# A transformer block on eight cores: side work of the cross attention in halves, zeros by DMA, two key splits on GpSimd

## The chip, the cores and the metric

The kernel runs on the 8 cores of one Trainium2 chip. Every core runs the same program on its own 128 of the 1024 tokens, with no traffic between cores. The metric is the device time in microseconds of the slowest core, lower is better.

## What is computed

Two blocks follow each other on 1024 tokens of 128 channels with 16 heads of 8. The first has self attention over the 1024 tokens (with modulation and a gate), cross attention over 6404 context rows, and an MLP; the second has cross attention over the same context, which is normalised first. All in float32:

```python
h = layer_norm(x) * (1.0 + scale_msa) + shift_msa
x = x + (mha(q, k, v of h) @ self_o_w + self_o_b) * gate_msa       # "own" below: 1024 keys
q = layer_norm(x, norm2_g, norm2_b) @ q_w + q_b
k, v = split(context @ kv_w + kv_b)                                # context: 6404 rows
x = x + mha(q, k, v) @ cross_o_w + cross_o_b                       # "cross"
x = x + mlp(modulated layer_norm(x)) * gate_mlp
q = ada_ln(x) @ Wq + bq;  k, v = split(ada_ln(context) @ Wkv + bkv)
x = x + attention(q, k, v) @ Wp + bp                               # "last"
```

Each core computes all keys and values itself, and the attention of its 128 tokens.

## The kernel before, in words

**Keys.** Keys are made in chunks of 512 context rows: 2 for own, 13 for cross, 13 for last. A chunk's keys are one float32 product on TensorE (`project_keys`, L980), taken out by ScalarE twice (`keys_out`, L560, in float32, and `first_part_out`, L569, rounded to bf16), and split into three bf16 parts whose sum is the float32 value: subtract, cast, subtract. The split is done by VectorE (`split_keys`, L775, lines 771 to 773) for the chunks computed early, and by GpSimd (`split`, L509, lines 515 to 519) for the chunks "beside", which are computed while another attention runs. ScalarE may take out a chunk's keys only when the chunk two before it is split (L565). The parts are stored in DRAM, by SP (L371) or, for cross, by GpSimd's queue (L527), in the order of the chunks. Chunk values are four products of 128 rows (`project_values`, L994) and one activation (L586).

**The ring.** Pairs of heads (8 pairs) are the unit of attention. For each pair SP loads the stored parts of that pair's keys into one of four ring slots (`load_pair`, L374): six loads of 16 rows each, 51 rows per head half with three rows of ones above (`load_ones`, L401, after `rows_cleared`). Own pair 4 goes into slot 0 when own pair 0 is scored, and so on. The ring tiles `keys0` to `keys3` are 128 partitions by 6528 bf16 columns. Rows 51 to 63 and 115 to 127 hold no keys, but cross pairs 0 and 1 (and last ones) score with zero-padded queries of all 128 rows (`padded_queries`), so these rows have to be zero by then. Before, GpSimd clears all of each slot in `PIECES` = 8 memsets, 32 in all (L500 to L504), right after the own tokens are normalised; the columns beyond 6404 are cleared again later (`pads_zeroed`).

**The start.** TensorE, ScalarE and VectorE make own keys, own queries and values, then the keys and values of cross chunks 0 to 6 (`EARLY` = 7), then own attention begins. SP's queue holds in order: stores of own keys, a part of the transposed context, for each of pairs 0 to 3 the ones and the pair's keys, another part of the transposed context, the late weights, two loads of natural context rows for `last` (`load_nat`, L360), then own pairs 4 to 7 and the cross pairs. A DMA on one queue is issued when the wait ahead of it is over; queue order is the order of the program.

**Attention.** A batch is 4 tiles of 128 keys of a pair: own has 2 batches per pair, cross and last 13. In batch g TensorE scores batch g+1 (L1087), scores "events" for the maxima of the pair after next (L1070, each 512 keys of one head of a pair; VectorE reduces it at L806, two PSUM banks in turn), does the side work that `BESIDE` lists for g, and sums values with the exponentials of g (L1107, after ScalarE's L622). Side work of the cross attention is for the last attention: chunks 2 to 12 (11 chunks), one chunk every `STEP` = 8 batches, with `turn` at batch 11 of its count, `keys` at 13 (`KEYS_AT`), the second activation (`part`) at 14 and `values` at 17 (`VALUES_AT`). In the cross attention ScalarE does the side entries one batch later than TensorE. All beside products share PSUM bank `X_BANK`, so values wait until keys are out (L997). `finish` (L1111) turns the sums of two pairs, L1118.

## Time and profile before

| | |
|---|---|
| median of 3 runs | 499.8 us (498.52, 500.21, 499.8) |
| profiled execution | 498.41 us |
| its span, slowest core (core 1) | 496.6 us, cores 486.5 to 496.6 |
| PE (TensorE matmul) busy | 435.5 us, 88% |
| DVE (VectorE) | 363.0 us, 73% |
| ACT (ScalarE) | 304.7 us, 61% |
| POOL (GpSimd) | 125.0 us, 25% |
| chain that ended last | PE 61%, DVE 27%, issue 4%, ACT 4%, POOL 2%, DMA 2% |
| own attention begins (first maxima) | 50.5 us |
| cross attention, maxima of its first pair | from 115 us |
| last attention, maxima of its first pair | from 324 us |

The span runs from the first to the last instruction of a core. L12 is line 12 of the kernel. SP is the engine that only issues DMAs; SPq marks its queue. PEld is the load of weights. Times of matmuls are modelled at their ends, so they overlap a little. "The granted clock" is the TensorE clock that the chip allowed, 1.00 being 2.4 GHz.

### The profile page before, as it was taken

The page shows a single profiled execution, that of the slowest core. Times are in us where ns is not written, and L with a number is a line of the kernel's source. Part 1 is how long each engine was busy: PE and PEld are TensorE (multiplying, and loading weights), DVE is VectorE, ACT ScalarE, POOL GpSimd, SP SyncE. Part 2 cuts the span into 40 slices and gives each one's busy share as a digit, 9 for nine tenths or more (in the row PEclk, how much of TensorE's full clock was granted, in tenths as well). Part 3 has the DMA queues.
Part 4 walks back from the last instruction along what each step waited for, and adds up shares of the span by engine and source line. Part 5 has one row for each costly group of instructions (what it writes and reads, how often), then busy time and mean ns, then how long its engine had stood idle before and what let it go on. Part 6 is the DMA issues. An engine that isn't in the chain of part 4 may idle for free.

```text
span 496.6 us, 11481 instructions; the slowest of 8 cores (486.5 to 496.6 us)
## 1 busy us (share of the span) xinstructions
PE 435.5 (88%) x4644; PEld 207.6 (42%) x4644; DVE 363.0 (73%) x870; ACT 304.7 (61%) x385; POOL 125.0 (25%) x172
## 2 busy tenths in 40 slices
PE   5767699878999999999999898887999999999885
PEld 5455254334434444444444443432344444444432
DVE  5768758727999888888888700397999999999801
ACT  1627156633447878787877788222467777677684
POOL 3933054570422434444444321000000000000000
PEclk9879569999999999999999989997999999999989
DMA  7358954994305564828111106993052562400000
GB/s 199 114 155 172 230 132 110 167 218 81 106 2 89 89 119 88 128 83 141 33 44 34 34 33 95 137 140 46 1 83 47 74 98 44 62 2 3 1 1 7
DMA packets 16685, 42.72 MB, mean 86 GB/s; under 512 B 3756, under 2 KB 10032, under 8 KB 14944
## 3 DMA queue, kind: packets, MB, share of 16 engines
q1 hardware_dynamic: 15224, 37.06, 39.8%
q0 software_dynamic: 1408, 4.92, 3.6%
q8 instruction: 37, 0.61, 0.6%
q14 instruction: 16, 0.13, 0.1%
HBM read 31.28 MB, written 10.69 MB: 85 GB/s over the span
## 4 chain that ended last, share of the span: by engine, by line
PE 61%; DVE 27%; issue 4%; ACT 4%; POOL 2%; DMA 2%; SPq 0%; POOLq 0%; DVEq 0%; ACTq 0%
PE ps L1107 20%; DVE max_part L806 18%; PE ps L1070 16%; PE ps L1087 10%; PE ps L991 5%; PE ps L1001 4%; ACT probs L622 2%; DVE kp L772 2%; PE ps L973 2%; DMA w<-in_w 2%; PE ps L1118 1%; DVE kp L773 1%; DVE kr L771 1%; PE ps L1032 1%; PE ps L1008 1%
## 5 line engine op out<-in xcount | busy, mean ns | idle before, releaser
L806 DVE TENSOR_REDUCE max_part<-ps 128x1 f32<-128x512 f32 (+2 forms) x422 | 279.4, 698 | 44.8 <-PE ps L1070 41.4
L622 ACT ACTIVATE probs<-ps 128x1024 f32<-128x1024 f32 (+1 forms) x224 | 224.7, 1009 | 104.1 <-PE ps L1087 103.2
L1107 PE MATMUL ps<-probs,last_values 128*17 128x256 f32 x816 | 67.0, 395 | 2.2 <-ACT probs L622 1.6
L1107 PE MATMUL ps<-probs,cross_values 128*17 128x256 f32 x816 | 65.7, 387 | 1.4 <-ACT probs L622 1.3
L1087 PE MATMUL ps<-cross_queries,keys 51*128 51x128 bf16 x816 | 62.4, 220 | 0.2 <-DVE cross_queries L800 0.2
L1070 PE MATMUL ps<-keys,last_queries 51*128 51x512 bf16 (+1 forms) x156 | 57.3, 377 | 2.1 <-DVE max_part L806 2.0
L1070 PE MATMUL ps<-keys,cross_queries 51*128 51x512 bf16 (+1 forms) x156 | 53.9, 375 | 5.8 <-DVE max_part L806 2.3
L1087 PE MATMUL ps<-last_queries,keys 51*128 51x128 bf16 x816 | 54.0, 221 | 0.5 <-DVE last_queries L800 0.5
L471 POOL TENSOR_TENSOR rstd<-mv,minus_half 128x4 f32<-128x4 f32 (+2 forms) x19 | 17.3, 912 | 106.7 <-DVE mv L726 106.7
L1087 PEld LDWEIGHTS ps<-cross_queries,keys 51*128 51x128 bf16 x816 | 38.3, 94 | 10.6 <-issue 8.9
L1087 PEld LDWEIGHTS ps<-last_queries,keys 51*128 51x128 bf16 x816 | 36.4, 95 | 12.8 <-issue 9.8
L1070 PE MATMUL ps<-keys,padded_queries 128*128 128x512 bf16 (+1 forms) x104 | 35.9, 391 | 5.5 <-DVE max_part L806 3.1
L858 DVE TENSOR_REDUCE num<-ps 128x16 f32<-128x64 f32 x24 | 4.2, 215 | 48.4 <-PE ps L1118 48.4
L515 POOL TENSOR_TENSOR kr<-kf,kp 128x512 f32<-128x512 f32 (+1 forms) x19 | 21.0, 1104 | 60.6 <-ACT kp L574 60.6
L1070 PEld LDWEIGHTS ps<-keys,cross_queries 51*128 51x128 bf16 x156 | 14.5, 93 | 46.0 <-issue 23.6
L566 ACT ACTIVATE kf<-ps,cols 128x512 f32<-128x512 f32 (+1 forms) x28 | 18.9, 674 | 21.0 <-PE ps L991 19.2
L1070 PEld LDWEIGHTS ps<-keys,last_queries 51*128 51x128 bf16 x156 | 14.5, 93 | 39.6 <-DVE max_part L806 32.8
L1008 PE MATMUL ps<-place,ident 128*128 128x512 bf16 x94 | 26.0, 381 | 1.2 <-DVE max_part L806 0.7
L1107 PEld LDWEIGHTS ps<-probs,last_values 128*17 128x17 f32 x816 | 14.0, 96 | 24.1 <-issue 17.2
L1107 PEld LDWEIGHTS ps<-probs,cross_values 128*17 128x17 f32 x816 | 14.0, 95 | 22.4 <-issue 12.9
L519 POOL TENSOR_TENSOR kp<-kr,kp 128x512 bf16<-128x512 f32 (+1 forms) x19 | 21.0, 1105 | 1.5
L1070 PEld LDWEIGHTS ps<-keys,padded_queries 128*128 128x128 bf16 x104 | 9.6, 97 | 27.9 <-DVE max_part L806 19.5
(140 smaller groups left out, 478.8 us busy)
## 6 DMA issues: line engine op xcount, KB each, us to landing
keys<-last_k_parts SPq DMA_DIRECT2D x48, 200.1 KB, 9.1
keys<-cross_k_parts SPq DMA_DIRECT2D x24, 200.1 KB, 7.2
cross_k_parts<-kp POOLq DMA_DIRECT2D x12, 384.0 KB, 10.7
last_k_parts<-kp SPq DMA_DIRECT2D x12, 384.0 KB, 2.9
keys<-cross_k_parts SPq DMA_DIRECT2D x24, 160.0 KB, 12.5
nat<-in_ctx SPq DMA_DIRECT2D x12, 256.0 KB, 2.9
keys<-own_k_parts SPq DMA_DIRECT2D x48, 32.0 KB, 3.8
last_values<-in_ctx_t SPq DMA_DIRECT2D x1, 1024.0 KB, 7.9
```

Of the source, the lines that this page charges most:

```text
L471: nc.gpsimd.tensor_tensor(rstd[:, slot, 0:tiles], mv[:, slot, 0:tiles, 1], minus_half[:, 0:tiles], ALU.pow).then_inc(sem("roots"), 1)
L515: nc.gpsimd.tensor_tensor(kr[:, i, r], kf[:, i, r], parts(0), ALU.subtract).then_inc(sem("pool_split"), 1)
L519: nc.gpsimd.tensor_tensor(parts(2), kr[:, i, r], parts(1), ALU.subtract).then_inc(split_done(c)[0], 1)
L566: nc.scalar.activation(kf[:, c.index % 2, 0:c.rows], ps[:, banks(c)[1], 0:c.rows], ACT.Identity, bias=KEYS[c.at.name][1])
L622: nc.scalar.activation(probs[:, g % 2, :, 0:n, :].rearrange("p s t q -> p s (t q)"), src, ACT.Exp, scale=SCALE).then_inc(sem(f"{at.name}_e ...
L806: nc.vector.tensor_reduce(max_part[:, p % 2, half, k:k + 1], src.rearrange("p b n -> p (b n)"), AX_X, ALU.max).then_inc(sem(f"{at.name}_ma ...
L991: nc.tensor.matmul(ps[:, banks(c)[1], 0:c.rows], KEYS[c.at.name][0], source(c)[:, 0:c.rows], start=True, stop=True).then_inc(sem("keyed"), 1)
L1001: last = nc.tensor.matmul(ps[0:r, banks(c)[2], t * P:(t + 1) * P], source(c)[:, t * P:t * P + r], VALUES[c.at.name], start=True, stop=True)
L1008: nc.tensor.matmul(ps[:, M_BANK + 1, :], ident16[:, :], place[:, 0:2, 0:2, :].rearrange("p s j r -> p s (j r)"), start=True, stop=True)
L1070: last = nc.tensor.matmul(ps[:, bank + k, 0:width], q, ring[n % SLOTS][rows, at.ring_at + c0:at.ring_at + c0 + width], start=True, stop=True)
L1087: last = nc.tensor.matmul(ps[:, S_BANK + 2 * (g % 2) + half, n * P:(n + 1) * P], keys[rows_of(half), at.ring_at + t * P:at.ring_at + (t + ...
L1107: last = nc.tensor.matmul(ps[32 * n:32 * n + VW, O_BANK, 0:2 * P], values[at.name][:, t, p, :], probs[:, g % 2, :, n, :], start=(t < TILES ...
```

## The change

Three things change.

1. **Zeros by DMA.** The 32 memsets of the ring and SP's wait for them are gone. An input `zeros` of 13 x 6404 bf16 (as 3202 float32) is added, and SP loads it into rows 51 to 63 and 115 to 127 of each slot, 8 loads, after the natural context and before own pair 4. TensorE waits for them before cross pair 0's first maxima.
2. **Early cross chunks 2 and 5** (the third and sixth) are split by GpSimd instead of VectorE. GpSimd does such a split in its loop over the cross chunks, before it stores that chunk.
3. **Side work in halves.** In the cross attention TensorE does the first 256 columns of a chunk's keys at batch 13 and the rest at 14, the first two tiles of its values at 16 and the others at 17 (before, all at 13 and at 17). ScalarE's first activation of keys moves from 13 to 14, next to the second. The first half of the values waits for it. `finish` stays where it was.

```diff
+SPLIT_THERE = (2, 5)
-PIECES = 8
-STEP, TURN_AT, KEYS_AT, VALUES_AT = 8, 11, 13, 17
+STEP, TURN_AT, KEYS_AT, VALUES_AT = 8, 11, 13, 16
@@ side work of the cross attention
-        BESIDE["cross"][g + KEYS_AT].append(("keys", c, 0))
+        BESIDE["cross"][g + KEYS_AT].append(("first keys", c, 0))
+        BESIDE["cross"][g + KEYS_AT + 1].append(("keys", c, 1))
         BESIDE["cross"][g + KEYS_AT + 1].append(("part", c, 0))
-        BESIDE["cross"][g + VALUES_AT].append(("values", c, 0))
+        BESIDE["cross"][g + VALUES_AT].append(("first values", c, 0))
+        BESIDE["cross"][g + VALUES_AT + 1].append(("values", c, 1))
...
-        g += -(g - VALUES_AT - 1) % STEP
+        g += -(g - VALUES_AT - 2) % STEP
@@ who splits
+        by_gpsimd = lambda c: c.beside or c in [chunks["cross"][k] for k in SPLIT_THERE]
...
-            if c.beside:
-                return sem("keys_split_beside"), sum(d.beside for d in all_chunks[:c.index + 1])
-            return sem("keys_split"), c.index + 1
+            if by_gpsimd(c):
+                return sem("keys_split_beside"), sum(by_gpsimd(d) for d in all_chunks[:c.index + 1])
+            return sem("keys_split"), sum(not by_gpsimd(d) for d in all_chunks[:c.index + 1])
@@ SP
             def load_ones(i):
-                sp.wait_ge(sem("rows_cleared"), 1 + (i + 1) * PIECES)
...
             for c in chunks["last"][:HEAD]:
                 load_nat(c)
+            for r in ring:
+                for first in (ROWS_USED, HALF + ROWS_USED):
+                    sp.dma_start(r[first:first + HALF - ROWS_USED, 0:CTX].bitcast(F32), a["zeros"]).then_inc(sem("rows_zeroed"), 16)
             for p in range(SLOTS, PAIRS):
                 load_pair(OWN, p)
@@ GpSimd
-            wide_cols = CTX_TILES * P // PIECES
-            for i, r in enumerate(ring):
-                for k in range(PIECES):
-                    nc.gpsimd.memset(r[:, k * wide_cols:(k + 1) * wide_cols].bitcast(F32), 0.0
-                                     ).then_inc(sem("rows_cleared"), 1)
-                if i == 0:
-                    ones_and_zeros(pool, CROSS, 4)
+            ones_and_zeros(pool, CROSS, 4)
...
-                if c.beside:
+                if by_gpsimd(c):
                     split(c)
@@ VectorE
-                split_keys(c)
+                if not by_gpsimd(c):
+                    split_keys(c)
@@ TensorE
-            def project_keys(c):
+            def project_keys(c, parts=(0, 1)):
...
-                nc.tensor.matmul(ps[:, banks(c)[1], 0:c.rows], KEYS[c.at.name][0], source(c)[:, 0:c.rows],
-                                 start=True, stop=True).then_inc(sem("keyed"), 1)
+                first = 0 if 0 in parts else min(2 * P, c.rows)
+                end = c.rows if 1 in parts else min(2 * P, c.rows)
+                product = nc.tensor.matmul(ps[:, banks(c)[1], first:end], KEYS[c.at.name][0], source(c)[:, first:end],
+                                           start=True, stop=True)
+                if 1 in parts:
+                    product.then_inc(sem("keyed"), 1)
...
-                if c.beside:
+                if c.beside and 0 in parts:
                     pe.wait_ge(sem("keys_out"), c.index + 1)
...
+                    if t // 2 in parts:
...
                     if at is CROSS and p == 0:
                         pe.wait_ge(sem("pads_zeroed"), SLOTS)
+                        pe.wait_ge(sem("rows_zeroed"), 16 * 2 * SLOTS)
```

## Rows read from the trace of the kernel before

**Rows 1.** Spans of the cores, with the mean granted TensorE clock.
```profile
core 1: 496.6 us, clock 0.947
...
core 4: 486.5 us, clock 0.964
```

**Rows 2.** Timeline, core 1: start us, us, engine, line, operation [idle before <-releaser].
```profile
18.70 9.10 POOL L503 MEMSET keys<- 128x408 f32 x24
...
19.45 8.62 DVE L772 CAST kp<-kr 128x512 bf16<-128x512 f32 x1
...
50.49 2.35 DVE L806 TENSOR_REDUCE max_part<-ps 128x1 f32<-128x1024 f32 x2
```

**Rows 3.** Timeline, core 4, the same steps, and a wait of ScalarE.
```profile
18.00 0.68 DVE L772 CAST kp<-kr 128x512 bf16<-128x512 f32 x1
...
33.47 0.69 ACT L566 ACTIVATE kf<-ps,cols 128x512 f32<-128x512 f32 x1 [1.56 <-DVE kp L773]
...
39.33 2.35 DVE L806 TENSOR_REDUCE max_part<-ps 128x1 f32<-128x1024 f32 x2
```

**Rows 4.** Timeline, core 4, TensorE: first maxima of own pair 4, first finish.
```profile
62.10 0.58 PE L1070 MATMUL ps<-keys,own_queries 51*128 51x512 bf16 x1 [3.38 <-issue]
...
71.57 0.66 PE L1118 MATMUL ps<-ident,sums 128*128 128x128 f32 x4
```

**Rows 5.** DMA issues, core 4: natural context; pair 4's last load: KB, us to landing.
```profile
nat<-in_ctx SPq DMA_DIRECT2D x2, 256.0 KB, 21.4
...
keys<-own_k_parts SPq DMA_DIRECT2D x1, 32.0 KB, 11.7
```

**Rows 6.** Timeline, core 4, SP's queue.
```profile
37.91 1.50 SPq L364 DMA_DIRECT2D nat<-in_ctx  x2
```

**Rows 7.** Windows, core 4: busy us (x count) per engine, then granted clock, DMA share, GB/s.
```profile
26.00:30.00 4.00, 4.00 (x23) 2.79 (x22) 2.40 (x8) 3.35 (x6) 3.33 (x7) 1.00 0.44 146
...
62.00:66.00 4.00, 3.90 (x20) 1.45 (x20) 1.38 (x2) 0.38 (x1) 0.00 (x0) 0.51 0.28 92
```

**Rows 8.** Timeline, core 1, TensorE: the same two steps as in rows 4.
```profile
73.20 0.39 PE L1070 MATMUL ps<-keys,own_queries 51*128 51x512 bf16 x1
...
80.05 0.66 PE L1118 MATMUL ps<-ident,sums 128*128 128x128 f32 x4
```

**Rows 9.** Timeline, core 1, VectorE in the cross attention, after values and keys.
```profile
208.75 0.69 DVE L806 TENSOR_REDUCE max_part<-ps 128x1 f32<-128x512 f32 x1 [0.87 <-PE ps L1070]
...
215.70 0.69 DVE L806 TENSOR_REDUCE max_part<-ps 128x1 f32<-128x512 f32 x1 [0.74 <-PE ps L1070]
```

**Rows 10.** Groups by line: GpSimd's subtraction: count, busy us, mean ns, idle before.
```profile
L515 POOL TENSOR_TENSOR kr<-kf,kp 128x512 f32<-128x512 f32 (+1 forms) x19 | 21.0, 1104 | 60.6 <-ACT kp L574 60.6
```

**Rows 11.** Timeline, core 1, SP's queue: a store of last keys, loads of last pairs.
```profile
207.11 0.38 SPq L371 DMA_DIRECT2D last_k_parts<-kp  x1
...
302.82 11.12 SPq L388 DMA_DIRECT2D keys<-last_k_parts  x24
```

**Rows 12.** DMA issues, core 1, about 207.1 and 313.0 to 313.9: KB, us to landing.
```profile
last_k_parts<-kp SPq DMA_DIRECT2D x1, 384.0 KB, 6.6
...
keys<-last_k_parts SPq DMA_DIRECT2D x3, 200.1 KB, 27.1
```

**Rows 13.** DMA issues of the whole span, core 1: stores of last keys, median landing.
```profile
last_k_parts<-kp SPq DMA_DIRECT2D x12, 384.0 KB, 2.9
```

**Rows 14.** Windows, core 1, while the transposed context and small loads run.
```profile
34.00:38.00 4.00, 4.00 (x31) 3.46 (x30) 1.81 (x3) 1.96 (x4) 0.25 (x1) 0.99 0.93 322
```

**Rows 15.** Chain that ended last, core 1: start us, us, what.
```profile
97.03 0.65 PE ps L991 x2
...
199.42 1.05 PE ps L991 x2
...
206.75 1.09 PE ps L1001 x8
...
210.49 0.58 PE ps L973 x4
```

More of the change, by code:

```diff
@@ L990, in project_keys, with project_values @@
                     pe.wait_ge(sem("keys_out"), c.index - 1)
-                nc.tensor.matmul(ps[:, banks(c)[1], 0:c.rows], KEYS[c.at.name][0], source(c)[:, 0:c.rows],
-                                 start=True, stop=True).then_inc(sem("keyed"), 1)
-            def project_values(c):
-                if c.beside:
+                first = 0 if 0 in parts else min(2 * P, c.rows)
[4 more added lines that the diff above has]
+                    product.then_inc(sem("keyed"), 1)
+            def project_values(c, parts=(0, 1)):
+                if c.beside and 0 in parts:
                     pe.wait_ge(sem("keys_out"), c.index + 1)
-                elif c.index >= 2:
+                elif c.index >= 2 and not c.beside:
                     pe.wait_ge(sem("values_out"), c.index - 1)
                 for t, r in enumerate(c.tiles):
-                    last = nc.tensor.matmul(ps[0:r, banks(c)[2], t * P:(t + 1) * P], source(c)[:, t * P:t * P + r],
-                                            VALUES[c.at.name], start=True, stop=True)
-                last.then_inc(sem("valued"), 1)
+                    if t // 2 in parts:
+                        last = nc.tensor.matmul(ps[0:r, banks(c)[2], t * P:(t + 1) * P], source(c)[:, t * P:t * P + r],
+                                                VALUES[c.at.name], start=True, stop=True)
+                if 1 in parts:
+                    last.then_inc(sem("valued"), 1)
             def keep_busy(at, where):
@@ L1172, in attend @@
                             turn_rows(c)
+                        elif what == "first keys":
+                            project_keys(c, (0,))
                         elif what == "keys":
-                            project_keys(c)
+                            project_keys(c, (1,) if at is CROSS else (0, 1))
+                        elif what == "first values":
+                            project_values(c, (0,))
                         elif what == "values":
-                            project_values(c)
+                            project_values(c, (1,) if at is CROSS else (0, 1))
                             made = c.index + 1
@@ L1287 @@
     shared = {
-        "x_all": x.reshape(-1, P, P).transpose(1, 0, 2), "w": w, "cols": cols, "rows": rows, "place": place, "ones": ones, "ctx_t": context.T,
+        "zeros": np.zeros((HALF - ROWS_USED, CTX // 2), np.float32), "x_all": x.reshape(-1, P, P).transpose(1, 0, 2), "w": w, "cols": cols, "rows": rows, "place": place, "ones": ones, "ctx_t": context.T,
         "ctx": context[:whole].reshape(-1, P, P).transpose(1, 0, 2), "ctx_rest": context[whole:],
```

## The prediction

> **What bounds the kernel now.** I read four views in this order. First the spans of the cores: the time is that of the slowest core, and core 4 is 10.1 us shorter than core 1 with the same program [rows 1]. So something happens to one and not to the other, and the second view, the timeline of the first 50 us, says what. On core 1 VectorE's cast of the second own key chunk lasts 8.62 us, all the while that GpSimd runs its last 24 memsets of ring pieces [rows 2]; on core 4 the same cast gets in between them and takes 0.68 us. From the start of that cast to VectorE's first reduce of own maxima core 1 needs 50.49 - 19.45 = 31.04 us, core 4 39.33 - 18.00 = 21.33 us [rows 2, 3]. The other six cores' traces show the 8.62 us too, so core 1 stands for seven. Core 4 is therefore a run of the kernel without the stall, in the same execution.
>
> Third, what core 4 made of that. It is 9.71 us ahead when own attention begins, and then TensorE stands for 3.38 us before the first maxima of own pair 4 [rows 4]. The last load of that pair was issued at 50.3 and took 11.7 us, so it landed at 62.0, where TensorE goes on; the wait is a DMA. Ahead of it in SP's queue are the transposed context, the weights and the two loads of natural context, issued at 37.9 and landed 21.4 us later, at 59.3 [rows 5, 6]. After the wait TensorE's granted clock is 0.51, near the lower level of 1.2 GHz [rows 7], and from the first pair-4 maxima to the first turned sums core 4 needs 71.57 - 62.10 = 9.47 us where core 1, at the full 2.4 GHz there, needs 80.05 - 73.20 = 6.85 us [rows 4, 8]. From the cast to that mark core 4 took 53.57 us and core 1 60.60 us: of 9.7 us gained, 7.0 are left. So what ends last in this stage without the stall is the load of pair 4.
>
> Fourth, the cross attention. Its chain goes between TensorE and VectorE's maxima. After each side step of TensorE (keys or values of a later chunk) VectorE stands idle for 0.87 us (values) or 0.74 us (keys) [rows 9], once each per chunk; there are 11 such chunks. Elsewhere in a period VectorE is the later one.
>
> **Memsets out, SP's wait on them out.** 32 memsets go, all off the path but for the stall they cause. With them gone every core has core 4's start: -9.7 us at the first own maxima. SP's loads of ones need no wait now; on core 4 they waited for nothing, so this adds nothing. GpSimd's first two stores of cross keys go out 2 to 4 us sooner than on core 4, into a stretch where the DMA engines were busy for 0.44 of the time [rows 7]: they take up to (1 - 0.44) x 4 = 2.2 us of transfer out of the queue that later backs up.
>
> **Third and sixth early chunk to GpSimd.** ScalarE waited 1.56 us for a split of VectorE on core 4 [rows 3]. On GpSimd a split is two subtractions of 1.10 us [rows 10] and a cast, by my estimate 3 us in all. The third chunk's split runs beside VectorE's modulation work, the sixth's beside the seventh's on VectorE; behind GpSimd's work only its own stores are queued. Following the waits from chunk to chunk I get VectorE done 1.3 us sooner. Bounds: -1.6 us, ScalarE's whole wait, and, if a cast of VectorE is held by a subtraction of GpSimd, +1.1. None of it reaches the sum, since pair 4's load is later anyway.
>
> **Zeros by DMA.** Eight loads of 13 rows x 12,808 bytes, 1.33 MB, are put in SP's queue between the natural context and own pairs 4 to 7. TensorE's wait for them, before cross pair 0, is some 35 us later and free. Their issue, eight at 0.46 us (24 such took 11.12 us [rows 11]), ends before pair 0 is scored. What costs is the queue. Loads into few partitions are slow: 24 loads of 16 rows (200.1 KB each), issued from 302.8 to 313.9 with nothing else to move, have their last landing 27.1 us after 313.5, at 340.6, which is 1.56 us each [rows 11, 12]. And what is issued behind waits: a store of 384 KB issued at 207.1, behind the six narrow loads of a cross pair, landed in 6.6 us where the median is 2.9 [rows 12, 13]. Bounds for the zeros: below, the rate of wide loads, 322 GB/s [rows 14], so 4.1 us; above, 8 x 1.56 = 12.5 us; by bytes (13 rows for 16) 10.2 us. They have the form of the narrow loads, so I take 10.6 us.
>
> The Trainium skill, page "SBUF — State Buffer", section "Door 1: The DMA port swizzle (why `[64,N]` ≈ `[32,N]`)", says that a load's rate depends on how many SBUF ports its partitions reach, and gives 104 GB/s for 16 neighbouring partitions; by it the zeros would take 12.8 us and the sum would be 2.2 us higher. The narrow rows above, 200.1 KB in 1.56 us or 128 GB/s, agree in kind.
>
> Now the mark: natural context lands at 59.3 - 2.2 = 57.1 in core 4's time; zeros 10.6; pair 4's six small loads 1.0: 68.7. TensorE wants them at 62.10 - 3.38 - 1.3 = 57.4, so it stands 11 us and its clock falls as on core 4: +9.47 gives 78.2, and core 1 is 19.45 - 18.00 = 1.45 us later: 79.7, against 80.05 now. **Start: -0.4 us.** Bounds: with wide-rate zeros 79.7 - 6.5 = 73.2, -6.9 us; with 12.5 us of zeros and no slack used 83.8, +3.8 us. The rest up to the cross attention only moves along.
>
> **Cross side work in halves.** Same multiplies, the same 11 chunks, one matmul more each. A half of the keys costs more than half: 260 columns 0.65 us, 512 columns 1.05 us [rows 15], 0.64 for 256, so two halves are 0.23 us longer. A half of the values is 0.58, as four transposes of that width are, against 1.09 for all [rows 15]. TensorE's slack against VectorE is 1.09 - 0.87 = 0.22 us (values), 1.05 - 0.74 = 0.31 us (keys). In halves: values first 0.58 - 0.22 = 0.36; the second follows with no bank wait between and with a row statistic for VectorE beside it, and I take 0.11 (between 0 and 0.36); together 0.47 for 0.87, -0.40. Keys: 0.64 - 0.31 = 0.33, then 0.41 with no statistic (between 0.33 and 0.64): 0.74 for 0.74, nothing. Against it: ScalarE now does the keys' two activations (0.69 us each at most [rows 3]) behind each other between two exponentials, and the first values, one step sooner, wait for the second of them; behind that wait on TensorE are the sums and the next scores. I take 0.2 us for it, between 0 and 0.7 (one activation). Per chunk -0.2, x 11: **cross: -2.2 us**, between -4.4 and +3.3.
>
> **Sum.** -0.4 - 2.2 = -2.6 us: the profiled execution goes from 498.4 (span 496.6, 1.8 around it) to 495.8. The three runs had a median of 499.8, 1.4 above the profiled one, so I forecast 499.8 - 2.6 = 497.2 us.
>
> **Rivals.**
> (A) *The zeros don't hold pair 4 back*: they move at the wide rate, or pair 4 overtakes them. For it: the narrow loads were timed alone, and between wide ones and GpSimd's stores theirs may be time that the 16 engines had to spare. Against: the store behind the narrow loads. Then the start gives -6.9, the whole -9.1: 490.7 us.
> (B) *The zeros' queue costs more than the stall did*, the slower side. One mechanism: SP's queue holds zeros ahead of own pair 4, at 1.56 us each and with no slack used, so pair 4 lands at 59.3 + 12.5 + 1.0 = 72.8 in core 4's time; the start is +3.8, and with nothing from the halves the time is 503.6 us. It decides from where pair 4 lands later than about 69 in core 4's time (70.6 in core 1's). The Trainium skill's port rule above points this way; by its 12.8 us the whole is 499.4 us.
> (C) *ScalarE's pair of activations stalls TensorE in each cross period* at 0.7 us for 11 chunks: cross +3.3, whole +2.9, 502.7 us. For: ScalarE and TensorE pass work to each other in every batch. Against: ScalarE waits for scores in nearly all of them.
> (D) *The stall stays*, since GpSimd's splits now meet VectorE's casts: each can hold one for 1.1 us, not for 8.6, as the next GpSimd step waits for a semaphore. The Trainium skill, same page, section "Who interferes with whom", calls the shared port pair an exclusive lock, held for an instruction; the trace shows a hold over 24 memsets [rows 2], longer than that rule gives. I give (D) 2 in 100; the zeros would still stand ahead of pair 4, so I put it where B is, 503.6 us.
>
> **How the numbers follow.** The forecast case (start -3 to +1.5, cross -3.5 to 0; 494 to 500.5) has 0.50, A 0.24, B 0.16, C 0.08, D 0.02. Some 0.3% (1.5 us) is what a measurement can tell from no change. Faster by more: all of A and 0.24 of the forecast case, 0.48. Within: 0.23 of it, 0.05 from B and C, 0.28. Slower: 0.24. A range of 491.0 to 502.5 leaves out the lower half of A's spread (0.12) and the far ends of B, C and D (0.08).
>
> **What would show it.** In the changed kernel: no VectorE cast over 1.2 us before 30 us; first own reduce near 39.5 on core 1 (right for the stall and the splits). Then TensorE idle for about 11 us before own pair 4's first maxima, the DMA share at 1 with low GB/s in that stretch, and the first turned sums near 79.7: right for the zeros. If they come at 73, A holds and the forecast fails; at 84, B. In the cross attention VectorE's two idle gaps of 0.87 and 0.74 should become four of 0.1 to 0.45, and a period of eight batches shorten by 0.2 us; a wait of TensorE for ScalarE's activation before the first values would mean C. The forecast fails most easily on one number, the time that eight 13-row loads take.

## The result, and the profile after

The changed kernel is slower: its median is 503.4 us, that of the kernel before 498.8 us, measured side by side. The ratio is 1.0101, with a 95% interval of 1.0071 to 1.0132, so about 5 us are lost where 2.6 were to be won. The forecast of 497.2 us and its range (up to 502.5) missed, and the sign too. The time is near that of rival B (503.6 us).

The profiled execution took 505.4 us. The spans of its cores (answering to [rows 1]):

```profile
core 0: 502.8 us, clock 0.939
core 1: 495.3 us, clock 0.958
core 2: 499.1 us, clock 0.945
core 3: 494.0 us, clock 0.945
core 4: 503.6 us, clock 0.938
core 5: 493.3 us, clock 0.959
core 6: 500.3 us, clock 0.942
core 7: 496.1 us, clock 0.955
```

Core 1, which was among the slowest before with 496.6 us, has become 1.3 us faster. Core 4, the fastest before with 486.5 us, is now the slowest. Cores 0, 2, 4 and 6 are the long ones, and each has a short neighbour. In the other eight executions of this kernel the slowest core is another one (6, 6, 5, 3, 7, 7, 0 and 2), so which cores are the long ones changes from one execution to the next. That some are long is the first thing to explain.

The stall is gone, as meant. The timeline of core 1 up to its own first reduce shows no VectorE step near the 8.62 us of [rows 2]; the longest stand beside GpSimd's splits of the third chunk (the first line) and of the sixth (start us, us, engine, line, operation):

```profile
31.11 1.26 DVE L772 CAST kp<-kr 128x512 bf16<-128x512 f32 x1
...
36.45 1.16 POOL L515 TENSOR_TENSOR kr<-kf,kp 128x512 f32<-128x512 f32 x1
36.77 1.40 DVE L771 TENSOR_TENSOR kr<-kf,kp 128x512 f32<-128x512 f32 x1 [1.40 <-ACT kp L574]
...
38.72 1.21 POOL L519 TENSOR_TENSOR kp<-kr,kp 128x512 bf16<-128x512 f32 x1
38.95 1.52 DVE L773 TENSOR_TENSOR kp<-kr,kp 128x512 bf16<-128x512 f32 x1
...
40.40 1.21 DVE L806 TENSOR_REDUCE max_part<-ps 128x1 f32<-128x1024 f32 x1
```

No cast of VectorE before 41 us is longer than 1.27 us on any of the eight cores. Own attention starts at 39.7 to 41.2 on all eight cores, 10 us earlier than 50.49 on core 1 before. What became of it stands in TensorE's timeline. On core 1 the answers to [rows 4, 8]:

```profile
70.70 0.58 PE L1078 MATMUL ps<-keys,own_queries 51*128 51x512 bf16 x1 [11.42 <-issue]
...
79.35 0.66 PE L1126 MATMUL ps<-ident,sums 128*128 128x128 f32 x4
```

and on core 4:

```profile
58.72 0.58 PE L1078 MATMUL ps<-keys,own_queries 51*128 51x512 bf16 x1 [3.05 <-issue]
74.36 0.58 PE L1078 MATMUL ps<-keys,own_queries 51*128 51x512 bf16 x1 [7.54 <-issue]
85.86 1.11 PE L1126 MATMUL ps<-ident,sums 128*128 128x128 f32 x4
```

Core 1 waits once, 11.4 us for own pair 4, and comes to its first turned sums at 79.35; forecast were 11 us and 79.7. Core 4 waits for pair 3 too, although that was issued before the zeros, goes on with pair 4 only at 74.4, and is at the same mark at 85.86. SP's queue says when things were issued, on core 1 and then on core 4:

```profile
38.77 0.92 SPq L368 DMA_DIRECT2D nat<-in_ctx  x2
39.73 4.01 SPq L422 DMA_DIRECT2D keys<-in_zeros  x8
48.93 8.99 SPq L392 DMA_DIRECT2D keys<-own_k_parts  x12
```

```profile
39.24 1.23 SPq L368 DMA_DIRECT2D nat<-in_ctx  x2
40.51 3.69 SPq L422 DMA_DIRECT2D keys<-in_zeros  x8
```

The two cores issue natural context within 0.5 us of each other, and it lands 21.5 us later on core 1 (at 60.3) and 28.6 us later on core 4 (at 67.8). The DMA issues of core 1 and of core 4 (KB, us to landing; answering to [rows 5]):

```profile
nat<-in_ctx SPq DMA_DIRECT2D x2, 256.0 KB, 21.5
```

```profile
nat<-in_ctx SPq DMA_DIRECT2D x2, 256.0 KB, 28.6
```

The windows of core 4 (columns as in [rows 7]) show the price in TensorE's clock. The granted clock is 0.50, the 1.2 GHz level, from 42 to 54, before the two waits shown above. It has come up to 0.84 at 54 to 58, goes down to 0.59 after the wait for pair 3, and is 0.50 again from 70 to 86, through the wait for pair 4 and the 12 us of work behind it:

```profile
42.00:46.00 4.00, 2.14 (x6) 0.52 (x6) 3.04 (x12) 0.00 (x0) 0.00 (x0) 0.50 1.03 141
...
54.00:58.00 4.00, 1.67 (x8) 1.47 (x8) 1.15 (x7) 1.51 (x2) 2.51 (x3) 0.84 1.00 185
58.00:62.00 4.00, 3.29 (x19) 1.46 (x20) 1.39 (x2) 0.38 (x1) 0.00 (x0) 0.59 0.90 227
...
70.00:74.00 4.00, 0.00 (x0) 0.00 (x0) 0.00 (x0) 0.00 (x0) 0.00 (x0) 0.50 0.18 61
74.00:78.00 4.00, 3.64 (x20) 1.46 (x20) 1.38 (x2) 0.38 (x1) 0.00 (x0) 0.50 0.03 6
...
82.00:86.00 4.00, 4.00 (x26) 2.25 (x26) 2.11 (x8) 1.93 (x4) 2.05 (x3) 0.50 0.26 91
```

At 42 to 46 the DMA share is 1.03 at only 141 GB/s: the engines are full, the bytes are few. Behind the first turned sums the two kernels differ by little. First turned sums, before and after, by core, and the middle of the eight:

```
core            0     1     2     3     4     5     6     7    middle
before       76.5  80.1  76.4  75.9  71.6  77.7  80.1  77.1   76.8
after        85.3  79.4  83.4  77.6  85.9  78.7  84.6  80.5   81.9
```

The slowest core went from 80.1 to 85.9. That is 5.8 of the 7.0 us between the two profiled executions. The cross stage, from TensorE's turn of the own heads (L1197, L1185 before) to that of the cross heads, has a middle of 204.2 us against 204.3 before.

### The profile page after: what moved, and what is told of

It reads as the page before. It is cut to its first block, busy times and chain, and to the rows that moved or that the text cites. A ratio compares the mean times of both kernels' runs of the same rounds, so it can differ in the third digit from the quotient of the medians.

```text
span 503.6 us, 11502 instructions; the slowest of 8 cores (493.3 to 503.6 us)
## 1 busy us (share of the span) xinstructions
PE 440.3 (87%) x4666; PEld 212.0 (42%) x4666; DVE 354.6 (70%) x864; ACT 302.5 (60%) x385; POOL 119.7 (24%) x146
## 4 chain that ended last, share of the span: by engine, by line
PE 61%; DVE 20%; issue 6%; DMA 5%; ACT 3%; POOL 2%; SPq 2%; POOLq 0%; DVEq 0%; ACTq 0%
PE ps L1115 21%; DVE max_part L806 15%; PE ps L1078 15%; PE ps L1095 11%; PE ps L994 5%; PE ps L1007 4%; DMA keys<-own_k_parts 3%; ACT probs L622 2%; PE ps L974 2%; SPq L392 2%; PE ps L1015 1%; PE ps L1126 1%; DMA nat<-in_x_all 1%; DMA own_k_parts<-kp 1%; DVE stats L713 1%
## 5 line engine op out<-in xcount | busy, mean ns | idle before, releaser
L1115 PE MATMUL ps<-probs,last_values 128*17 128x256 f32 x816 | 65.5, 387 | 2.2 <-ACT probs L622 1.6
L1095 PE MATMUL ps<-cross_queries,keys 51*128 51x128 bf16 x816 | 59.7, 218 | 0.2 <-DVE cross_queries L800 0.2
L1078 PE MATMUL ps<-keys,cross_queries 51*128 51x512 bf16 (+1 forms) x156 | 52.1, 374 | 4.6 <-DVE max_part L806 1.8
L515 POOL TENSOR_TENSOR kr<-kf,kp 128x512 f32<-128x512 f32 (+1 forms) x21 | 23.3, 1110 | 80.6 <-ACT kp L574 80.6
L1015 PE MATMUL ps<-place,ident 128*128 128x512 bf16 x94 | 27.6, 400 | 1.2 <-DVE max_part L806 0.8
L1078 PE MATMUL ps<-keys,own_queries 51*128 51x512 bf16 x32 | 15.8, 526 | 14.2 <-issue 10.6
L519 POOL TENSOR_TENSOR kp<-kr,kp 128x512 bf16<-128x512 f32 (+1 forms) x21 | 23.8, 1134 | 1.7
## 6 DMA issues: line engine op xcount, KB each, us to landing
keys<-cross_k_parts SPq DMA_DIRECT2D x24, 160.0 KB, 11.6
```

What stands on the lines that cost most here:

```text
L515: nc.gpsimd.tensor_tensor(kr[:, i, r], kf[:, i, r], parts(0), ALU.subtract).then_inc(sem("pool_split"), 1)
L519: nc.gpsimd.tensor_tensor(parts(2), kr[:, i, r], parts(1), ALU.subtract).then_inc(split_done(c)[0], 1)
L1015: nc.tensor.matmul(ps[:, M_BANK + 1, :], ident16[:, :], place[:, 0:2, 0:2, :].rearrange("p s j r -> p s (j r)"), start=True, stop=True)
L1078: last = nc.tensor.matmul(ps[:, bank + k, 0:width], q, ring[n % SLOTS][rows, at.ring_at + c0:at.ring_at + c0 + width], start=True, stop=True)
L1095: last = nc.tensor.matmul(ps[:, S_BANK + 2 * (g % 2) + half, n * P:(n + 1) * P], keys[rows_of(half), at.ring_at + t * P:at.ring_at + (t + ...
L1115: last = nc.tensor.matmul(ps[32 * n:32 * n + VW, O_BANK, 0:2 * P], values[at.name][:, t, p, :], probs[:, g % 2, :, n, :], start=(t < TILES ...
```

## The experiments

Two kinds of kernel follow: the changed kernel with one thing undone or moved, and the kernel before with one thing done. Ratios are all to the kernel before, which ran beside each group, and 0.1% is 0.5 us. Most ratios are known to 0.3%, so a difference of two of them is known to some 0.45%, 2.3 us.

### What stands ahead of pair 4

**Zeros behind.** The loads of zeros moved below own pairs 4 to 7:

```diff
-            for r in ring:  # eight loads of zeros
-                ...
             for p in range(SLOTS, PAIRS):
                 load_pair(OWN, p)
+            for r in ring:  # eight loads of zeros
+                ...
```

> The changed kernel, with its eight loads of zeros issued behind own pairs 4 to 7 and not ahead of them. Theory (the zeros hold pair 4 back by their own 10 us): on the odd cores, where natural context landed at 60.6, pair 4 lands at about 62 and not at 70.7, TensorE waits about 3 us for it and not 11.4, and the first turned sums come at 71 to 73; on cores 0, 4 and 6, where natural context itself landed at 68, pair 4 lands at 69 to 70 and the first turned sums come near 80, if the zeros are only one of two causes there. The whole is then 496 to 498 us. If the zeros are also what made the loads ahead of them slow on those cores, all cores are alike and the whole is 493 to 495 us, ratio to the kernel before 0.99. Rival (the backlog is from the stores and loads ahead, the zeros are hidden): first turned sums stay at 79 to 86 and the whole at 503.

494.9 us, ratio 0.9914 (0.9881 to 0.9946). The zeros in that place cost 1.9%, 9.3 us. This is the time of the second case, in which the zeros also slow what stands ahead of them. Its reason holds in part: natural context lands 3 to 9 us sooner than in the changed kernel on cores 0, 4 and 6, but some 4 us later on cores 1, 3 and 5. The first turned sums come at 74.0 to 78.0 on seven cores, and at 66.4 on core 6. The wait of core 4 for pair 4 is halved, and not gone (timeline of TensorE, this kernel):

```profile
66.54 0.58 PE L1078 MATMUL ps<-keys,own_queries 51*128 51x512 bf16 x1 [3.64 <-issue]
```

**Half of them ahead.** Four loads ahead (`ring[:2]`), four behind (`ring[2:]`).

> The changed kernel with four of its eight loads of zeros ahead of own pairs 4 to 7 and four behind. All eight ahead cost 503.4 us, none ahead 494.9. Theory (each load ahead costs its own time in the queue, 8.5 / 8 = 1.1 us): 499 us, ratio 1.000. Rival (there is a point from which zeros hold pair 4, below it they are hidden): near 495. Rival (any zeros in that stretch upset the transfers of the neighbouring core): near 503.

500.5 us, ratio 1.0012 (0.9981 to 1.0042), in the middle. None, four, eight ahead: 0.9914, 1.0012, 1.0101. Each load costs 1.2 us, with no point below which it is hidden.

**Twice as many loads of half the width.**

```diff
-                    sp.dma_start(r[first:first + HALF - ROWS_USED, 0:CTX].bitcast(F32), a["zeros"])...
+                    for part in (slice(0, CTX // 2), slice(CTX // 2, CTX)):
+                        sp.dma_start(r[first:first + HALF - ROWS_USED, part].bitcast(F32), a["zeros"][...])...
```

> The changed kernel with each load of zeros cut into two of half the width: 16 loads, the same bytes, in the same place in SP's queue. If their price goes by byte or by engine time, nothing changes: ratio 1.010. If it goes by load (1.1 us each), it doubles: 1.027, 512 us.

502.9 us, ratio 1.0067 (1.0038 to 1.0095). The price doesn't go by the load.

**In ScalarE's queue.** The zeros leave SP's queue, and ScalarE issues them with `nc.scalar.dma_start` as it enters own attention, when it has nothing to do.

> The changed kernel with the same eight loads of zeros, at about the same moment (38 to 41 us), issued by ScalarE in its own queue, so that they no longer stand ahead of pair 4 in SP's. Theory (it is the order in SP's queue that holds pair 4): pair 4 passes them, first turned sums as with the zeros behind (74 to 78), 494 to 496 us. Rival (it is the time of the DMA engines, whichever queue the zeros are in): pair 4 lands as late as with the zeros in SP's queue, 502 to 504 us. In between, if the engines serve the two queues in turn: pair 4 is held by part of the zeros, 498 to 500 us.

499.9 us, ratio 1.0005 (0.998 to 1.0029): the case in between. Pair 4 no longer stands behind the zeros, but the loads that stood ahead of them now share the engines with them. The DMA issues of core 1 in this kernel:

```profile
keys<-in_zeros ACTq DMA_DIRECT2D x8, 162.6 KB
...
nat<-in_ctx SPq DMA_DIRECT2D x2, 256.0 KB, 28.3
```

Natural context took 21.5 us on this core with the zeros behind it in the same queue, and 28.3 with them beside it; in the middle of the eight cores it is 23.1 and 28.7. Another queue avoids the order and keeps the load on the engines; the two halves of the price are about equal (0.0096 of 0.0187 is given back by leaving the queue, the rest only by moving the bytes in time).

**Weights behind too.** The other thing ahead that own attention doesn't need, the rest of the weights (960 KB, used at the own heads, at 91 to 96 us in this kernel):

```diff
             load_ctx_t(3)
-            sp.dma_start(w[:, W_EARLY:, :], ...).then_inc(sem("w_loaded"), 16)
             for c in chunks["last"][:HEAD]:
                 load_nat(c)
             for p in range(SLOTS, PAIRS):
                 load_pair(OWN, p)
+            sp.dma_start(w[:, W_EARLY:, :], ...).then_inc(sem("w_loaded"), 16)
+            for r in ring:  # eight loads of zeros
+                ...
```

> The changed kernel with the zeros and the rest of the weights (960 KB) issued behind own pairs 4 to 7. Theory (what stands ahead of pair 4 in the queue sets its landing, each transfer by its own time): 960 KB at the 230 to 320 GB/s of wide loads is 3 to 4 us less ahead of pair 4 than in the kernel with the zeros alone behind: TensorE hardly waits, its clock stays up, first turned sums at 68 to 70 on the odd cores, whole 491 to 493 us, ratio 0.985. Rival (GpSimd's stores of cross keys share the engines and set the landing): no better than with the zeros alone behind.

487.2 us, ratio 0.9784 (0.9744 to 0.9823), 16 us below the changed kernel and 2.2% below the kernel before. It is 4 us less than the theory's lowest: the weights weigh more in the queue than their bytes at the rate of wide loads, 3 to 4 us. Core 4 of this kernel, SP's queue, and TensorE at pair 4 and at the first turned sums:

```profile
49.59 20.97 SPq L392 DMA_DIRECT2D keys<-own_k_parts  x24
70.62 0.41 SPq L421 DMA_DIRECT2D w<-in_w  x1
71.08 4.69 SPq L424 DMA_DIRECT2D keys<-in_zeros  x8
```

```profile
60.63 0.37 PE L1078 MATMUL ps<-keys,own_queries 51*128 51x512 bf16 x1 [0.22 <-issue]
...
67.45 0.66 PE L1126 MATMUL ps<-ident,sums 128*128 128x128 f32 x4
```

No wait is left on most cores, the clock stays up from 54 on, and the first turned sums come at 65.5 to 70.7; the middle and the slowest core are both 9.4 us ahead of the kernel before:

```profile
54.00:58.00 4.00, 4.00 (x39) 2.00 (x39) 2.83 (x10) 2.29 (x4) 2.65 (x4) 1.00 0.36 104
58.00:62.00 4.00, 3.58 (x43) 1.95 (x35) 3.27 (x12) 3.23 (x6) 2.92 (x3) 1.00 0.51 137
```

**Weights behind, zeros ahead.** The changed kernel with only the load of the weights moved.

> The changed kernel with the rest of the weights (960 KB) behind own pairs 4 to 7 and the zeros (1.33 MB) still ahead. Theory (whatever stands ahead of pair 4 costs its time; with the zeros behind, moving the weights too gave 1.3%): 1.010 - 0.013 = 0.997, 497 us. Rival (the narrow zeros are the whole of it, the wide weights pass beside them): 1.008 to 1.010.

500.1 us, ratio 1.0006 (0.9979 to 1.0033), above the theory's 497 and clear of the rival. With the weights out of the way the zeros ahead (1.33 MB) cost 1.0006 - 0.9784 = 2.2%, 11 us; with the zeros behind, the weights ahead (0.98 MB) cost 0.9914 - 0.9784 = 1.3%, 6.5 us, and with the zeros ahead too, 1.0101 - 1.0006 = 0.95%, 4.7 us. So zeros aren't alone in this: with no stall, both loads cost time ahead of pair 4. The narrow zeros cost 7.0 to 8.3 us per MB in the pairs of kernels here, and the wide weights 4.2 to 6.6 (the 4.2 by the table of stall and queue below).

**Natural context behind pair 5.** The kernel above with zeros and weights behind, and the two loads of natural context moved below pair 5.

> The kernel with zeros and weights behind own pairs 4 to 7 (487.24 us), with the two loads of natural context (512 KB) behind own pair 5. Theory (no pair waits any more on most cores; VectorE first needs natural context well after 65): within 1 us of 487.2, at best 486, since only one core in eight still waited 1.6 us. Rival (natural context now comes late for VectorE's statistics, which TensorE's turns wait for): 488 to 490.

487.4 us, ratio 0.9756 (0.9723 to 0.9789), the same as without it. No pair waits for the queue any more, so there is nothing to win by shortening it.

### The stall and the queue

**The stall gone, and nothing else.** The kernel before with the memsets out and the zeros behind own pairs 4 to 7; no splits by GpSimd, no halves:

```diff
-            wide_cols = CTX_TILES * P // PIECES
-            for i, r in enumerate(ring):
-                ...
-                    nc.gpsimd.memset(r[:, ...].bitcast(F32), 0.0).then_inc(sem("rows_cleared"), 1)
+            ones_and_zeros(pool, CROSS, 4)
```

> The kernel before with one thing of the change: the 32 memsets and their waits are out and the zeros come by DMA, but behind own pairs 4 to 7, so that they hold no pair back. No splits by GpSimd, no halves. The prediction took core 4 of the kernel before as the model of this kernel: 7.0 us of the 9.7 are left at the first turned sums, so 492 to 493 us, ratio 0.986. Theory now (core 4 had its transfers 10 us before the other cores; when all eight start early their transfers fall together, natural context lands at 60 to 68 and not at 57 to 59, and the load of pair 4 takes back nearly the whole): first own reduce near 39 to 41, first turned sums at 73 to 78 on most cores, with two groups of cores some 5 us apart, whole 498 to 500 us, ratio 0.998 to 1.003.

494.1 us, ratio 0.9915 (0.9881 to 0.9948). First turned sums at 70.3 to 74.4, a middle of 72.1: near that of core 4 in the kernel before (71.6), as the prediction wanted it. So the theory that the load of pair 4 takes back nearly the whole is refuted. But the middle before was 76.8, so the gain is 4.7 us there, and 4.2 in the time, where the prediction had read 7.0. On its slowest core:

```profile
65.20 0.58 PE L1076 MATMUL ps<-keys,own_queries 51*128 51x512 bf16 x1 [3.19 <-issue]
74.38 0.66 PE L1124 MATMUL ps<-ident,sums 128*128 128x128 f32 x4
```

**The stall kept, the weights behind.**

> The kernel before, memsets and stall and all, with only the load of the rest of the weights behind own pairs 4 to 7. Theory (with the stall VectorE is late by as much as the queue is, so that the stall and the queue hide each other): the time stays within 1 us of the kernel before, 498 to 499. Rival (the queue costs the stalled cores too, as core 1 and 6 with first turned sums at 80.1 and not 76 suggest): 495 to 496.

499.4 us, ratio 1.001 (0.9981 to 1.004): the theory. In this execution two cores happened to run without the stall, with their own first reduce at 40.5 and 41.6 where the others had 49.0 to 50.7, and they show by the way what it costs once the queue is in order. Their first turned sums are at 66.4 and 67.5, some 10 us ahead of the other cores' middle (77.3); core 4 of the kernel before was 5.2 us ahead of its middle. The spans:

```profile
core 0: 492.6 us, clock 0.950
core 1: 482.3 us, clock 0.965
core 2: 493.0 us, clock 0.955
...
core 7: 484.9 us, clock 0.960
```

**Both.** The stall gone, zeros and weights behind, and neither splits nor halves.

> The kernel with zeros and weights behind own pairs 4 to 7, with neither halves nor splits: the kernel before but for the stall (memsets out) and the order of SP's queue. If halves (2.0 us) and splits (2.3 us) add up: 491.5 us, ratio 0.986. Then the queue's order is worth 0 with the stall (499.4 against 498.6) and the stall is worth 8 us with the queue in order, 4.5 us with it as it was: the two hide each other. If they don't add up (both shorten the same stretch): 489 to 490 us.

490.9 us, ratio 0.9833 (0.9784 to 0.9882), as if halves and splits add up. So, of the kernel before:

```
                                stall there   stall gone
weights ahead of pair 4            1.000        0.9915
weights behind it                  1.001        0.9833
```

Alone the queue's order is worth nothing and the stall 4.2 us; with the queue in order the stall is worth 8.8 us. Each hides the other. By the times alone this is just clear of their uncertainty: the two steps differ by 4.6 us, known to some 3.3. The two cores above that escaped the stall show the same.

**The exchange of memsets for zeros as it was made.** The change without splits and halves.

> The kernel before with the memsets out and the zeros in SP's queue ahead of own pairs 4 to 7, as in the change, but no splits by GpSimd and no halves. If the parts add up (1.010, plus 0.0065 without the halves, plus 0.0043 without the splits): 1.021, 509 us. As my prediction had it, the start -0.4 us: 0.999, 498 us. If the wait for pair 4 hides the splits, so that only the halves count: 1.017.

505.7 us, ratio 1.0121 (1.0085 to 1.0158), between the theories. Against the same kernel with the zeros behind (0.9915) the zeros cost 2.1%, 10.3 us. This part alone accounts for the whole loss of the change.

### Halves and splits

**No halves**, from the changed kernel: the four entries of the plan back to two, and `VALUES_AT` to 17.

> The changed kernel with the cross side work in one piece again, as in the kernel before. As predicted, the halves save 2.2 us: then this is 505.6 us, 1.014 of the kernel before. By the trace of the changed kernel, in which the cross stage is only 0.3 us shorter, they are worth nothing: 503.4 us, 1.010. Rival C (ScalarE's pair of activations stalls TensorE): it is faster than the changed kernel by 3 us, 500.5 us.

507.3 us, ratio 1.0166 (1.0133 to 1.02), against 1.0101: 3.2 us in favour of the halves, and no sign of rival C.

**No halves, with the queue in order.**

> The kernel with zeros and weights behind own pairs 4 to 7 (487.24 us, no wait for a DMA in own attention), with the cross side work in one piece again. What the halves are worth where no transfer blurs it: the prediction says 2.2 us (489.4 us); the comparison made from the kernel with the zeros ahead gave 3 to 4 us (490 to 491); a cross stage 0.3 us longer, as between the profiles of before and after, would give 487.5.

489.2 us, ratio 0.9818 (0.9787 to 0.9849), against 0.9784: 1.7 us, and the middle of the cross stages is 204.3 us against 203.3.

**Halves alone**, in the kernel before.

> The kernel before with the cross side work in halves and nothing else. The prediction says -2.2 us, ratio 0.9956; undoing them in the changed kernel gave 0.0065 (0.9935), in the kernel with its queue in order 0.0034 (0.9966). If they are worth something only because other cores' phases differ, 0.999 to 1.001.

497.4 us, ratio 0.9984 (0.9955 to 1.0013). Three comparisons of times give the halves 3.2, 1.7 and 0.8 us, known to 2.3, 2.5 and 1.4: all have the sign of the forecast, and one is clear of its uncertainty. The profiles show less. The middle of the cross stages, averaged over the eleven kernels with halves, is 203.9 us (203.3 to 204.5), and over six without it is 204.6 (204.3 to 205.2; the kernel before, no halves with zeros ahead and with the queue in order, stall gone, stall kept, both). That is 0.7 us.

**No splits**, `SPLIT_THERE = ()`, from the changed kernel.

> The changed kernel with the third and sixth early chunk split by VectorE again. Theory (the splits don't reach the end): first own reduce 0 to 1.5 us later than 39.7 to 41.2, pair 4 lands at the same time, the whole stays at 503 to 504 us. Rival (with the splits on GpSimd the stores of cross keys go out closer together and crowd the queue, which makes cores 0, 4 and 6 wait three times): those cores wait only for pair 4, their first turned sums come at 80 to 82, and the whole is 499 to 501 us.

506.4 us, ratio 1.0144 (1.0109 to 1.0179), against 1.0101. That is above the theory (503 to 504) and clear of its rival: taking the splits out gains nothing.

**No splits, with the queue in order.**

> The kernel with zeros and weights behind own pairs 4 to 7, with both early chunks split by VectorE again. The prediction gives the splits 1.3 us (between 1.6 and -1.1) at the first own maxima; here nothing later hides it, so 488.5 us. The profile of the changed kernel without the splits had its first own reduce 0.5 us earlier in the middle of the eight cores than with them: by that 486.8 us.

489.5 us, ratio 0.9817 (0.9782 to 0.9853), against 0.9784. By these two the splits give 1.6 to 2.1 us, each less than its own uncertainty, and no profile shows where: the own first reduce is in the middle at 39.7 without and 40.2 with them (zeros ahead), and at 40.0 and 40.2 (queue in order). And without halves they show nothing: 0.9833 without splits (both out), 0.9818 with. With the zeros ahead the parts don't even add up: neither part 1.0121, splits only 1.0166, halves only 1.0144, both 1.0101. With the zeros ahead the slowest core is another one in nearly every execution, and a part of 2 us can't be read there. What the splits are worth stays open.

## Why the prediction was wrong, step by step

**The bound before.** Right: the stall on seven cores, and behind it the load of pair 4. That they hide each other is what the four numbers of stall and queue show.

**Own start near 39.5 with no stall.** Right: 39.7 to 41.2.

**The zeros: 10.6 us in the queue.** Right, and so was the choice among its bounds. On core 1 pair 4 lands 10.4 us after natural context (the forecast: 11.6, its own loads included). The eight loads cost 9.3, 10.3 and 11 us in three pairs of kernels, and the price is in proportion to their number. By the Trainium skill, page "SBUF — State Buffer", section "Door 1: The DMA port swizzle (why `[64,N]` ≈ `[32,N]`)", whose 104 GB/s gave 12.8 us, it would have been 2 us more. Here 1.33 MB and pair 4's own small loads went in 10.4 us together, which is 128 GB/s or more, at least the rate of the narrow loads in [rows 12].

**The step that failed: the stall's removal, in the sum "Start: -0.4 us".** Take the 10.6 us of zeros out of the forecast's mark: 79.7 - 10.6 = 69.1 against 80.05, which is a gain of 11.0 us from the stall's end and its slack. Measured by itself it is 4.2 us. The term was 6.8 us too large, and the whole forecast was off by 7.6 us (+5.0 for -2.6). The exchange as it was made loses 6.0 us, the price of the zeros less the 4.2 us gained. With the price of 10.3 us that adds up by construction, since it comes from the same kernel; with the other two prices, 9.3 and 11, it comes to 5.1 and 6.8. The 11.0 are made of 7.0 read from core 4, 2.2 of slack, and 1.7 because pair 4's own loads got 1.0 us where core 4 has 62.0 - 59.3 = 2.7. What was wrong in them:

- *Core 1 stood for seven cores.* It and core 6, at 80.1, were the slowest of the kernel before; the middle was at 76.8. The forecast compared the new mark of one core with the old mark of the worst, and so read 7.0 us where the middle gained 4.7. For core 1 itself the mark was right within 0.4 us (79.35 against 79.7), and that is luck: natural context landed 1.7 us later than forecast, pair 4 came 1.2 us sooner after it, and the stretch to the turned sums took 8.65 us for 9.47. The time is the slowest core's, and that is another one now.
- *The slack of 2.2 us, and pair 4's own loads.* Natural context was to land at 57.1 in core 4's time, 58.6 in core 1's. The soonest of the eight cores had it at 59.5, core 1 at 60.3. The slack didn't show. With the zeros behind and the stall gone, pair 4 came 2.7 us after natural context on core 1 (61.8 and 59.1), not 1.0.
- *Core 4's queue as the model of eight.* In the kernel before, core 4 issued natural context at 37.9 and the others at 44.9 to 51.1. In the changed kernel all eight do it within 2 us, and of each two neighbours one lands it at 59.5 to 61.8 and the other at 62.3 to 68.3. The four late ones have first turned sums at 83.4 to 85.9, and three of them wait for pair 3 too. With the zeros behind (the stall gone, and nothing else) core 4 was a fair model of the middle, 71.6 for 72.1, and only the slowest core, at 74.4, was missed. So this mistake weighs most with the zeros ahead. Whether the transfers of all cores at the same time are its cause isn't shown.

Rival B had the time and the sign, and not the whole mechanism: it put pair 4 at 12.5 us of zeros with no slack used, on core 1. The zeros took less, the slack was missing as it said, and on core 1 the mark didn't move (79.35 for 80.05). The loss is on the other cores. Its own condition (pair 4 later than 70.6 in core 1's time, 70.7 measured) was just met, and it separates little: the forecast itself had 68.7 + 1.45 = 70.15. That B's 503.6 lies 0.2 us from the measured median is luck. It had 0.16, too little for a case that needs only that one core in eight does worse than the two that were read.

**Rival A** (zeros hidden) is refuted by the kernels with none, four and eight ahead. **D** (the stall stays) is refuted by VectorE's casts, of which the longest before 41 us is 1.27 us (the forecast's sign was none over 1.2). **C** (ScalarE's pair of activations): on core 1 TensorE's one wait for it in the cross attention, 0.6 us, was there before, and the kernels with halves are faster.

**Splits -1.3 us, not reaching the sum.** The 1.3 us at the own first reduce didn't come: it is 0.5 us later in the middle with the splits than without. Whether something of them reaches the sum stays open. The bound that a subtraction holds a cast was met and exceeded: four VectorE steps on core 1 are longer by 2.6 us in all (1.26, 1.40, 0.71 and 1.52 for 0.43, 0.69, 0.43 and 0.69). By the Trainium skill, page "SBUF — State Buffer", section "Who interferes with whom", a lock is held for an instruction. The holds here fit that: the subtractions end 0.56 and 0.54 us after the GpSimd step that ran as they began. The hold of 8.62 us over 24 memsets in the kernel before doesn't [rows 2], and there the measurement decides.

**Halves -2.2 us, between -4.4 and +3.3.** Right in sign. The times (0.8 to 3.2 us) allow the size; the profiles' cross stages, 0.7 us shorter, say that it was too large. In VectorE's timeline of core 1 in the changed kernel, after the two halves of values and then of keys:

```profile
207.97 1.29 DVE L806 TENSOR_REDUCE max_part<-ps 128x1 f32<-128x512 f32 x2 [0.36 <-PE ps L1078]
209.72 1.29 DVE L806 TENSOR_REDUCE max_part<-ps 128x1 f32<-128x512 f32 x2 [0.26 <-PE ps L1078]
...
216.24 1.02 DVE L806 TENSOR_REDUCE max_part<-ps 128x1 f32<-128x512 f32 x2 [0.32 <-PE ps L1078]
217.86 0.43 DVE L806 TENSOR_REDUCE max_part<-ps 128x1 f32<-128x260 f32 x1 [0.60 <-PE ps L1078]
```

Values leave 0.62 us where 0.47 were forecast and 0.87 were before [rows 9]; keys leave 0.92 in this period and 0.32 + 0.44 = 0.76 in the next, for the 0.74 forecast. Together that is 0.07 to 0.23 us less per chunk, where 0.40 less were to come from these gaps.

## What to carry to other kernels

When several cores run the same program and one of them escapes a stall, its trace shows the chain without the stall. Here it gave the middle of the eight within 0.5 us when the stall alone was taken out, but not the slowest core, and not what a fuller queue does to all of them. Read the mark on all cores, compare middle with middle and slowest with slowest, and don't take the gain from the slowest core before. Before something is put into a DMA queue that later loads stand in, ask of each entry ahead of the next needed one whether it is needed sooner: here 2.3 MB of zeros and weights in the wrong place cost 16 us, and moving a few lines won them. A stall and a full queue can hide each other, so that neither shows its whole price until the other is gone.

## What the runs showed of the hardware

**Neighbouring cores.** Cores 0 and 1, 2 and 3, 4 and 5, 6 and 7 seem to share something in their transfers. Issue time of natural context and its us to landing, by core:

```
core                     0            1            2            3            4            5            6            7
changed kernel      40.0+28.3    38.8+21.5    39.6+22.7    38.7+20.8    39.2+28.6    39.0+22.4    40.3+26.8    38.3+23.5
without halves      39.7+27.8    38.2+22.6    40.2+28.2    38.7+27.5    39.3+28.2    38.4+22.6    38.5+22.1    41.2+27.3
16 narrow loads     41.0+27.8    40.7+23.8    40.2+27.2    39.3+21.4    39.8+26.0    38.3+22.4    39.8+22.1    37.9+18.4
```

Of two neighbours the one that issues later mostly waits longer: over the seven kernels with zeros ahead in SP's queue, in 22 of the 25 pairs that issue at least 0.5 us apart, by 2.9 us in the middle. But this alone doesn't single the neighbours out, since it holds for any two cores: for those that aren't neighbours it is 87 of 118, by 1.75 us, and of the 105 ways to divide eight cores into four pairs, 21 have 2.9 us or more.

The spans say it more clearly. Take the 53 executions of these seven kernels whose times enter the ratios, and each core's span against the mean of its execution and against that core's mean in its kernel. When a core is long, its neighbour tends to be short: the correlations of the four pairs are -0.39, -0.27, -0.51 and -0.34, in the mean -0.38, where the mean of the other 24 pairs is -0.10. No other of the 105 divisions has one as low. In 24 executions with the stall gone and the zeros behind or in ScalarE's queue it isn't there (-0.06); the kernel before and the kernels with their queue in order lie between (-0.24 and -0.27). This is a pattern; no kernel here gave one core of a pair less to move, so the cause isn't shown.

**GpSimd holds more than casts.** VectorE's subtractions of two float32 tiles took 1.40 and 1.52 us for 0.69 beside GpSimd's, on core 1 of the changed kernel.

**A second queue.** Loads in ScalarE's queue don't wait for SP's, but slow them: natural context landed 28.7 us after its issue in the middle of the eight cores, for 23.1.
